# Cross-attention and a mixture of experts in one kernel: the front reordered, with constant products on TensorE in its pauses

**Profiler page.** How to read it: one execution, slowest core, us unless ns; L and a number is a source line. 1 busy time by engine, 2 the same in 40 slices (tenths; PEclk the granted TensorE clock), 3 DMA queues, 4 the chain that set the end, 5 groups by cost and what they waited for, 6 DMA issues and landing times.

```text
span 177.9 us, 2978 instructions
## 1 busy us (share of the span) xinstructions
PE 111.6 (63%) x676; PEld 95.4 (54%) x676; DVE 95.7 (54%) x383; ACT 66.3 (37%) x170; POOL 89.6 (50%) x107
## 2 busy tenths in 40 slices
PE   2688305545350007998988999998989899830000
PEld 2567205445230005787877989887876798720000
DVE  3466880749898203476563558555357584455013
ACT  4164416316103035553633646364544554500000
POOL 8535884577447787777100177200000677776740
PEclk9999955555555556999999999999999999997555
DMA  3999992101411111133333245332243434356411
GB/s 74 302 390 398 395 416 107 44 20 44 118 31 45 44 46 44 59 104 118 94 92 87 72 116 138 105 101 67 63 114 80 112 109 123 87 160 124 103 44 59
DMA packets 21464, 21.57 MB, mean 121 GB/s; under 512 B 2299, under 2 KB 18376, under 8 KB 21192
## 3 DMA queue, kind: packets, MB, share of 16 engines
q1 hardware_dynamic: 19400, 17.18, 29.8%
q0 software_dynamic: 2048, 4.20, 9.2%
HBM read 11.28 MB, written 10.09 MB: 120 GB/s over the span
## 4 chain that ended last, share of the span: by engine, by line
PE 56%; issue 14%; DVE 12%; POOL 7%; DMA 5%; ACT 2%; POOLq 1%; SPq 1%; DVEq 0%
PE bank L967 14%; PE bank L946 10%; PE bank L949 7%; PE bank L947 7%; PE bank L958 6%; PE bank L892 4%; POOL x_sorted L396 3%; PE bank L934 3%; DMA xT<-x_cols 3%; POOL w_raw L406 2%; DVE x L628 2%; PE bank L912 2%; DVE attn L610 2%; DMA w_raw<-y_sorted,slots 1%; DVE st L651 1%
## 5 line engine op out<-in xcount | busy, mean ns | idle before, releaser
L406 POOL DMA_INDIRECT w_raw<-y_sorted,slots x32 | 32.6, 1018 | 53.6 <-DMA y_sorted<-ob 44.7
L396 POOL DMA_INDIRECT x_sorted<-xn,slots x32 | 31.8, 995 | 14.0 <-issue 11.3
L777 DVE TENSOR_TENSOR y<-bank,sg 128x256 f32<-128x256 f32 x53 | 22.2, 423 | 29.8 <-ACT sg L507 28.4
L507 ACT ACTIVATE sg<-bank 128x256 f32<-128x256 f32 x53 | 20.3, 384 | 42.7 <-PE bank L949 42.7
L946 PE MATMUL bank<-w,xhT 128*128 x53 | 24.1, 455 | 15.0 <-ACT xhT L500 10.7
L967 PE MATMUL bank<-w,yT 128*128 x212 | 28.4, 276 | 1.2 <-DVE ob L785 0.7
L967 PEld LDWEIGHTS bank<-w,yT 128*128 128x128 f32 x212 | 25.9, 192 | 1.6 <-issue 1.6
L949 PE MATMUL bank<-w,xlT 128*128 x53 | 21.4, 404 | 0.0
L947 PE MATMUL bank<-w,xhT 128*128 x53 | 21.4, 403 | 0.0
L946 PEld LDWEIGHTS bank<-w,xhT 128*128 128x128 f32 x53 | 10.2, 193 | 19.3 <-issue 17.8
L485 ACT ACTIVATE xn<-x,nbias,rstd 128x128 f32<-128x128 f32 x16 | 6.6, 481 | 29.7 <-DVE nbias L659 29.7
(11 more groups left out here) (114 smaller groups left out, 158.6 us busy)
## 6 DMA issues: line engine op xcount, KB each, us to landing
xt<-x_sorted SPq DMA_DIRECT2D x25, 128.0 KB, 2.7
y_sorted<-ob SPq DMA_DIRECT2D x25, 128.0 KB, 1.9
w_raw<-w_cols SPq DMA_DIRECT2D x4, 512.0 KB, 7.7
x_sorted<-zeros SPq DMA_DIRECT2D x2, 960.0 KB, 13.6
x_sorted<-zeros SPq DMA_DIRECT2D x1, 1472.0 KB, 14.7
x<-x_rows SPq DMA_DIRECT2D x4, 256.0 KB, 7.7
xT<-x_cols SPq DMA_DIRECT2D x4, 256.0 KB, 7.8
w<-w_cols SPq DMA_DIRECT2D x1, 1024.0 KB, 11.7
```

Of the source, the lines that this page charges most:

```text
L396: nc.gpsimd.indirect_dma_start(out=x_sorted[g], out_offset=bass.IndirectOffsetOnAxis(ap=slots[:, b, i:i + 1], axis=0), in_=xn2[:, b * J + ...
L406: nc.gpsimd.indirect_dma_start(out=ga[:, b, i, :], out_offset=None, in_=y_sorted[g], in_offset=bass.IndirectOffsetOnAxis(ap=slots[:, b, i: ...
L507: nc.scalar.activation(sg[:, k % NSG, :], h_ps[k % 2][:, 0:F], ACT.Silu).then_inc(s_sg, 1)
L777: nc.vector.tensor_tensor(y[:, k % NY, :], h_ps[k % 2][:, F:2 * F], sg[:, k % NSG, :], ALU.mult).then_inc(s_y, 1)
```

**Timings so far.**

| what | value |
|---|---|
| median of three runs | 180.34 us (179.74 to 181.81) |
| profiled execution | 179.65 us, span 177.9 us |
| TensorE busy | 111.6 us, 63% of the span |
| VectorE busy | 95.7 us, 54% |
| GpSimd busy | 89.6 us, 50% |
| ScalarE busy | 66.3 us, 37% |
| granted TensorE clock, mean | 0.821 |
| first expansion starts | 67.07 us |
| last contraction ends | 157.89 us |

**Reference program.**

```python
x = x + xattn(layernorm(x), ctx, ctx, Wq, bq, Wk, bk, Wv, bv)   # softmax over 77 keys, one head
x = x + ffn(layernorm(x), w1, w2, router_w)

def ffn(x, w1, w2, router_w):
    probs = softmax(x @ router_w.T)
    topk_w, sel = top_k(probs, 2)
    combine = (one_hot(sel, E) * topk_w[..., None]).sum(axis=1)
    h = einsum('td,eid->tei', x, w1)               # E = 8, 512 rows of w1
    y = h[..., 256:] * silu(h[..., :256])
    return einsum('tei,ehi,te->th', y, w2, combine)
```

**Patch.** Loads, and the lists of all five engines, are put in another order. The constant products (`stir`) multiply a tile of ones by itself into a bank that nobody reads afterwards; they stand between TensorE's steps of the front, 36 in all. Batch 3's attention, its counting and its normalisation move into the first two pairs of the loop. Two of the eight low parts of w1 are made by VectorE instead of GpSimd. The value projection is done in two halves. The experts of the next pair are read right after the expansion.

```diff
 # SyncE
             load_w1(1)
+            load_rows(2)
+            load_cols(2)
             load_w1(2)
             load_w1(3)
-            load_rows(2)
-            load_cols(2)
             fill(0)
 # GpSimd
             first_norm(0)
-            first_norm(1)
             split_w1(0)
             split_w1(1)
-            first_norm(2)
+            first_norm(1)
             split_w1(2)
             split_w1(3)
+            first_norm(2)
             second_norm(0)
             first_norm(3)
             split_w1(4)
...
             split_w1(5)
             second_norm(2)
-            split_w1(6)
-            split_w1(7)
             scatter(1, 0)
             scatter(1, 1)
+            scatter(2, 0)
             second_norm(3)
-            scatter(2, 0)
             scatter(2, 1)
 # ScalarE
-            move_k(1)
             round_w1(0)
             round_w1(1)
+            move_k(1)
             move_xw(0)
             softmax_exp(0)
+            round_w1(2)
+            round_w1(3)
+            move_eT(0)
             move_keys(1)
-            round_w1(2)
-            move_eT(0)
-            round_w1(3)
-            move_xw(1)
-            softmax_exp(1)
             round_w1(4)
             round_w1(5)
             normalise(0)
+            move_xw(1)
+            softmax_exp(1)
             move_eT(1)
...
             softmax_exp(3)
+            normalise(2)
             move_eT(3)
-            normalise(2)
-            normalise(3)
...
                     move_yT(q - 1)
+                if q == 1:
+                    normalise(3)
 # VectorE
+            rep_bv()
             scores(0)
-            rep_bv()
+            move_u()
             first_stats(1)
-            move_u()
-            scores(1)
-            move_v()
-            first_stats(2)
+            move_v(0)
             attend(0)
             second_stats(0)
             select(0)
-            first_stats(3)
+            first_stats(2)
             keep_ranks(0)
             pack(0)
             norm_bias(0)
-            scores(2)
+            scores(1)
+            move_v(1)
+            first_stats(3)
             attend(1)
             second_stats(1)
             select(1)
+            scores(2)
             keep_ranks(1)
-            scores(3)
+            tile_table(0)
+            for e in range(W1_POOL, E):
+                split_w1(e)
             norm_bias(1)
-            tile_table(0)
             attend(2)
             second_stats(2)
             select(2)
+            scores(3)
             keep_ranks(2)
             pack(1)
             norm_bias(2)
-            attend(3)
-            second_stats(3)
-            select(3)
-            keep_ranks(3)
-            pack(2)
-            norm_bias(3)
...
                     move_o(q - 2)
+                if q == 0:
+                    attend(3)
+                    second_stats(3)
+                    select(3)
+                if q == 1:
+                    keep_ranks(3)
+                    pack(2)
+                    norm_bias(3)
 # TensorE
+            def stir(n):
+                pe.wait_ge(s_onesb, 1)
+                pe.wait_ge(s_k, 2)
+                for _ in range(n):
+                    nc.tensor.matmul(k_ps[:].rearrange("p (j d) -> p j d", d=P), ones_b[:],
+                                     ones_b[:].unsqueeze(1).to_broadcast([P, J, P]), start=True, stop=True)
...
             route_values()
-            fold_query(1)
-            score(1)
-            project_values()
+            project_values(0)
             pe.wait_ge(s_ident, 1)
             transpose_attn(0)
             weigh_values(0)
+            fold_query(1)
+            score(1)
+            project_values(1)
+            stir(3)
+            count(0)
+            stir(3)
             transpose_attn(1)
-            count(0)
+            stir(3)
             weigh_values(1)
+            stir(3)
             score(2)
+            stir(3)
+            count(1)
+            stir(3)
             transpose_attn(2)
-            count(1)
+            stir(3)
             score(3)
             weigh_values(2)
+            stir(6)
+            count(2)
+            stir(3)
             transpose_attn(3)
-            count(2)
-            weigh_values(3)
+            stir(6)
...
                         expand(q, k, experts[k])
+                    if q + 1 < PAIRS:
+                        load_experts(q + 1)
                 if q + 1 < PAIRS:
                     transpose_rows(q + 1)
-                if q == -1:
+                if q == 0:
+                    weigh_values(3)
+                if q == 1:
                     count(3)
...
                     contract(q - 2, experts)
-                if 0 <= q and q + 1 < PAIRS:
-                    load_experts(q + 1)
```

**After the run.** New time over old: 0.956, so faster.

The changed kernel took 172.71 us (median of ten runs, 171.22 to 175.35), the kernel before 180.92 us (median of ten, 179.74 to 185.17). The ratio is 0.956, with a 95% interval of 0.951 to 0.961: about 8 us faster. Ratios and intervals are taken from the fast runs alone, so they are not quite the quotients of the medians. The profiled execution took 172.38 us, with a span of 170.6 us.

The account below looks back on a forecast made before the run. Bounds: the front's batch-to-batch chain and GpSimd's queue, with batch 3's normalisation behind scatters. Gains of 5.5 us up to tile 4 and 2.5 in the loop sum to 8.0, giving 172.5 us, between 168 and 177.5.

Parts of the forecast that it names:

- The front: Stretch up to the loop's real start: earlier scatters and a shorter way to tile 4 gain 5.5 us together.
- Twelve scatters instead of eight: From the scatters' start to tile 4's multiplication: 19.3 us instead of 21.6, so 2.3 gained.
- Such a wait: After pairs 0 and 1 run early, VectorE and ScalarE wait until twelve scatters and batch 3's normalisation are over.
- The earlier scatters: In the front: about 1.7 us from two VectorE steps beside a GpSimd split, 1.5 from batch 0's earlier attention and faster clock.
- The loop: TensorE's 4.1 us of gaps before the expansion: register loads moved behind it are hidden by six matmuls, gaining 2.5 us.
- The constant products: Standing ahead of real work in the front, they take away some of the estimated 1.5 us; no separate size given.
- strongest way to slower: The 36 constant products stay at half clock; 10.5 of their 15.5 us on the chain would bring 183 us.
- The tail: The end of the kernel moves along unchanged.

Follow-up runs that it names:

- the unchanged kernel measured beside it: The changed kernel profiled and timed again with no edit, not the kernel before the change: 172.04 us, ratio to before 0.948.

**Why the time was forecast well, and the sum was not.**

The forecast was 172.5 us, a gain of 8.0, and the changed kernel took 172.71 against 180.92 before. Two errors of opposite sign met in that sum: the front gained more than forecast and the loop almost nothing. That the total came out so close is in part luck.

**The front: named rightly, sized too small.** The forecast said that the loop's real start is set by the normalisation of batch 3, which waits for a GpSimd step behind scatters, and that the scatters start earlier. That start moved forward, and this is the main cause of the gain: the scatters of batch 1 start at 49.09 us instead of 53.15, and tile 4 (the first tile of the third pair), behind which the loop runs on, is multiplied at 67.81 instead of 74.73. That is 6.9 us of the 7.3 us by which the span became shorter. The forecast had 5.5. Two runs show the cause by intervention. With batch 3 put back into the front and the rest of the change kept, the kernel took 176.68 us: that rest, chiefly the new order of batches 0 to 2, is worth about half of the gain, the place of batch 3 about 4 us. And with nothing but batch 3's GpSimd step moved ahead of four scatters, it took 166.51 us: the loop had still been waiting for this step.

**Twelve scatters instead of eight.** The forecast counted 15.2 us for them, 1.8 for rstd and bias, 1.65 for the normalisation and 0.7 up to tile 4, 19.3 in all. The trace shows 15.2, 1.6, 1.65 and 0.3: 18.7 against 21.6 before. So the gain of this part was 2.9 and not 2.3. The first expansion moved by 15.4 us, from 67.07 to 51.70, but the fourth pair's only by 8.0 us, from 76.47 to 68.48: about half was lost again, 5.1 us of it in a pause ahead of that pair. Such a wait was forecast.

**The earlier scatters.** Forecast: 1.7 us from two VectorE steps that are no longer held while GpSimd makes the last low parts of w1 (its splits), and 1.5 from batch 0 and the clock. Measured: 4.06. The two steps went from 0.88 and 1.19 to 0.17 us each, which is 1.7. The rest came out at 2.3 and not 1.5: VectorE turned to batch 2's softmax sums 3.0 us earlier (41.39 against 44.43), and batch 3's scores, which VectorE now takes in between, cost 0.7. Part of the 3.0 the forecast had not seen: a third step of VectorE, the comparison for the tile table, took 2.04 us before, over a GpSimd split and on the chain of waits, and takes 0.27 now, in another place. No run put this step back alone, nor the new order of batches 0 to 2, so their shares are read from the two traces and not shown by a run. And 4.06 is one execution: in four other profiles of kernels with the same work up to there, the scatters start between 47.1 and 47.8 us. With the two splits given back to GpSimd one of the two steps took 1.19 us again, up to the end of the split, and the kernel 173.55 us against 172.04 for the unchanged kernel measured beside it, with intervals that overlap; how much the splits cost depends on which step falls beside one. The Trainium skill, page SBUF — State Buffer, section on who interferes with whom, describes this as a lock: a VectorE instruction in a two-port mode, as `tensor_scalar` may be, and a GpSimd instruction exclude each other for the whole length of the one that has the lock, and so do a VectorE instruction with two SBUF inputs and a GpSimd instruction that reads SBUF. The trace agrees, as the held step ends within 0.03 us of the split.

**The loop: wrong.** The forecast took 2.5 us for reading the next pair's experts into TensorE's registers right after the expansion, where six products would hide it. That step failed. From tile 4 to the last contraction it took 82.9 us against 83.15 before, a gain of 0.3. The waits tell why: 4.1 us ahead of the expansion became 2.9 us ahead of the transposition of rows, and the idle time of the weight loads at these places grew from 7.8 to 12.2 us. With the reads put back where they were, the gap was ahead of the expansion again (2.2 us), and the kernel took 171.09 us, so nothing was lost. The read holds TensorE's list in either place; it was moved within the same pair, and not hidden. The half-clock fourth pair of the changed kernel does not mask a gain: from the fifth pair's expansion to the last contraction it takes 77.9 us, against 78.1 before and 77.4 with the reads put back.

**The constant products.** The forecast gave them no term of their own, only that they take away some of what the clock gives; and its strongest way to slower had most of their 15.5 us on the chain. Only two blocks, of 1.28 and 1.19 us, stood there. Without all 36 the kernel took 171.93 us, against 172.71 and 172.04 in two sets of runs with them: no difference that these runs can tell. From batch 1's softmax sums to batch 2's it took 10.2 us without them, and with them 8.9 us in four profiles and 10.6 in two, in which the clock fell on the way in spite of them (from 38 to 40 us it was 0.50 in the first profile of the changed kernel, and 1.00 in the second, where it held). The Trainium skill, page TensorE: Matmul & The Clock Gate, section on why this matters for kernels, advises against long idle gaps between bursts of matmuls, since the clock falls in them. The traces agree on the clock (from 26 to 50 us 0.50 before, and 0.72 to 0.93 in stretches of 6 us in the first profile after). But little of it reached the scatters: without the products they start at 48.07 us, with them between 47.1 and 47.8 where the clock held, and at 49.09 in the first profile.

**The tail.** Forecast to move along unchanged: from the last contraction to the end it is 20.0 us before and 19.9 after.

**What to carry to other kernels.**

When a queue works in the order of its list, look at what small step stands in it behind long ones, and who waits for that step: here one normalisation step of 1.3 us, four scatters further up, was worth over 5 us, while neither the constant products nor the moved reads gave a gain that the runs could show. Moving the cause of a gap does not by itself hide the gap; see first which work of the same engine would run meanwhile, and whether the cause lets that engine go on. Check a forecast term by term, since a good sum can hold a wrong term.

**What the runs showed of the hardware.**

The same instruction lists had the scatters start at 49.09 us in one profile and at 47.49 in another, because the clock was half or full (granted 0.50 from 38 to 40 us, or 1.00 from 36 to 40) while batch 3 was scored and batch 2's values were weighed (for the scores 1.84 or 1.02 us for the same eight matmuls). And the clock column of the profile without the constant products said 1.00 from 26 to 32 us, while a group of matmuls there took 2.17 us, as it did at 0.50 before.
